# Transposing h with VectorE blocks and sixteen SBUF transfers instead of TensorE, for three of eight batches

### What is the reference?

```python
h = jnp.maximum(_layernorm(x), 0.0)
q, k, v = (h @ W + b for each of Wq, Wk, Wv)          # heads of 64
scores = einsum(q, k) / 8 + (1 - adj) * -1e9
x = x + softmax(scores) @ v @ Wo + bo
h = jnp.maximum(_layernorm(x), 0.0)
x = x + einsum('nm,bmd->bnd', adj, h) @ W1 + b1
```

### Which lines change?

For batches 5, 6 and 7 (n >= 5) TensorE's `turn_h` is left out. VectorE normalises h already in the last step (c = 3) of batch n-2, instead of c = 0 of batch n-1, and then transposes each 128x512 tile within blocks of 32 by 32 into a new buffer `h_blocks`. Sixteen SBUF-to-SBUF transfers issued by SyncE move each block row and column (32 partitions x 8 pieces of 32 elements) to its place, into the space of h itself. ScalarE and VectorE make hT's parts from there, in the same place of their order as before, and ScalarE waits for all sixteen transfers and for the last q and k product that reads the old hT. TensorE's `scores` of c = 2 no longer waits for the drain of the transposed h.

```diff
--- before.py
+++ after.py
@@ -105,6 +105,10 @@
         xr = sb("xr", [P, RING, NT, D])
         adjn = xr[:, RING - 1, 0, :].rearrange("p (t m) -> p t m", t=NT)
         h = sb("h", [P, NT, D])
+
+        QUAD = 32
+        h_blocks = sb("h_blocks", [P, DC, NT, P])
+        h_turned = h[:, :, :].rearrange("p t d -> p (t d)").rearrange("p (k n) -> p k n", n=N)
         hT = split_pair("hT", [P, DC, N])
 
         K_HI, K_LO, Q_HI, Q_LO = range(4)
@@ -197,6 +201,9 @@
         stats2, mv2_ready, rs2_ready, z_ready, xb_ready = (sem(n) for n in ("stats2", "mv2_ready", "rs2_ready", "z_ready", "xb_ready"))
         h_first_ready, nm1_ready, nm2_ready = sem("h_first_ready"), sem("nm1_ready"), sem("nm2_ready")
         h2_hi_done, h2_ready = sem("h2_hi_done"), sem("h2_ready")
+        h_blocks_ready, h_turned_ready = sem("h_blocks_ready"), sem("h_turned_ready")
+        FIRST_BY_BLOCKS = 5
+        QUADS = P // QUAD
 
         def f32(ap):
             return ap.bitcast(F32)
@@ -282,6 +289,15 @@
                 sp.wait_ge(drained["w1"], b * NT + NT)
                 sp.dma_start(out[b].rearrange("(t p) d -> p t d", p=P), xr[:, b % RING, :, :]).then_inc(x_stored[b % RING], 16)
 
+            def turn_blocks(n):
+
+                sp.wait_ge(h_blocks_ready, (n - FIRST_BY_BLOCKS + 1) * NT)
+                for a in range(QUADS):
+                    for q in range(QUADS):
+                        source = h_blocks[a * QUAD:(a + 1) * QUAD, :, :, q * QUAD:(q + 1) * QUAD].rearrange("p k t j -> p (k t) j")
+                        to = h_turned[q * QUAD:(q + 1) * QUAD, :, :].rearrange("p k (t m) -> p (k t) m", t=NT)[:, :, a * QUAD:(a + 1) * QUAD]
+                        sp.dma_start(to, source).then_inc(h_turned_ready, 16)
+
             load_w_after("wo", "wq")
             load_w_after("w1", "wk")
             load_x(3)
@@ -292,6 +308,8 @@
                     sp.wait_ge(mask_ready, 1)
                     sp.wait_ge(filled["adj"], 2)
                     load_x(RING - 1)
+                if c == 3 and FIRST_BY_BLOCKS <= i + 2 < NB:
+                    turn_blocks(i + 2)
                 if c == 0 and i >= 3:
                     store_out(i - 3)
                 if c == 0 and i >= 3 and i - 3 + RING < NB:
@@ -428,7 +446,12 @@
 
             def hi_of(kind, n, part):
                 acc = banks_of(kind, n)[part]
-                act.wait_ge(filled[kind], filled_count(kind, n, part))
+                if kind == "ht" and n >= FIRST_BY_BLOCKS:
+                    act.wait_ge(h_turned_ready, (n - FIRST_BY_BLOCKS + 1) * QUADS * QUADS * 16)
+
+                    act.wait_ge(filled["qk"], count_of(n * PAIRS - 1, 1))
+                else:
+                    act.wait_ge(filled[kind], filled_count(kind, n, part))
                 if kind == "qk":
                     c, ring = n % PAIRS, n % 2
                     if n >= 2:
@@ -443,6 +466,8 @@
                     act.activation(v[:, n % 2, part, :, 0, :], acc[:, :].rearrange("p (h d) -> p h d", h=H), ACT.Copy).then_inc(hi_done[kind], 1)
                 elif kind == "ht" and n == 0:
                     act.activation(flat(hT[0][:, chunks_of(part), :]), acc[:, :], ACT.Relu).then_inc(hi_done[kind], 1)
+                elif kind == "ht" and n >= FIRST_BY_BLOCKS:
+                    act.activation(hT[0][:, chunks_of(part), :], h_turned[:, chunks_of(part), :], ACT.Relu).then_inc(hi_done[kind], 1)
                 elif kind == "ht":
                     act.activation(tokens_from(hT_of(n)[0], part), turned(acc[:, :]), ACT.Relu).then_inc(hi_done[kind], 1)
                 elif kind == "adj":
@@ -620,6 +645,8 @@
                        f32(v[:, n % 2, part, :, 0, :]), drained[kind])
                 elif kind == "ht" and n == 0:
                     lo(flat(hT[1][:, chunks_of(part), :]), acc[:, :], flat(f32(hT[0][:, chunks_of(part), :])), drained[kind], op0=ALU.max)
+                elif kind == "ht" and n >= FIRST_BY_BLOCKS:
+                    lo(hT[1][:, chunks_of(part), :], h_turned[:, chunks_of(part), :], f32(hT[0][:, chunks_of(part), :]), drained[kind], op0=ALU.max)
                 elif kind == "ht":
                     lo(tokens_from(hT_of(n)[1], part), turned(acc[:, :]), f32(tokens_from(hT_of(n)[0], part)), drained[kind], op0=ALU.max)
                 elif kind == "adj":
@@ -740,7 +767,16 @@
                     drain_both("y", NB - 3)
                 if 1 <= g and g + 2 <= LAST:
                     drain_both("qk", g + 2)
-                if c == 0 and 1 <= i and i + 1 < NB:
+                if c == 3 and FIRST_BY_BLOCKS <= i + 2 < NB:
+                    n = i + 2
+                    normalise(h, xr[:, n % RING, :, :], mv1, rs1, rs1_ready, h_ready, n)
+                    if n > FIRST_BY_BLOCKS:
+
+                        dve.wait_ge(h_turned_ready, (n - FIRST_BY_BLOCKS) * QUADS * QUADS * 16)
+                    for t in range(NT):
+                        dve.wait_ge(h_ready, n * NT + t + 1)
+                        dve.transpose(h_blocks[:, :, t, :], h[:, t, :].rearrange("p (k m) -> p k m", k=DC)).then_inc(h_blocks_ready, 1)
+                if c == 0 and 1 <= i and i + 1 < FIRST_BY_BLOCKS:
                     normalise(h, xr[:, (i + 1) % RING, :, :], mv1, rs1, rs1_ready, h_ready, i + 1)
                 if g == LAST:
                     normalise(z, xr[:, (i - 1) % RING, :, :], mv2, rs2, rs2_ready, z_ready, i - 1)
@@ -948,7 +984,7 @@
                 pe.wait_ge(drained["qk"], count_of(g, 1))
                 if g >= 1:
                     pe.wait_ge(logit_ready, g * 2 * NT)
-                if g % PAIRS == 2 and g // PAIRS + 1 < NB:
+                if g % PAIRS == 2 and g // PAIRS + 1 < FIRST_BY_BLOCKS:
 
                     pe.wait_ge(drained["ht"], count_of(g // PAIRS + 1, 1))
                 if g == 3:
@@ -1053,7 +1089,7 @@
                 if g == 2:
                     turn_adj()
                 qk_phase(g + 2, 1, ALL_K[1:])
-                if c == 1 and i + 1 < NB:
+                if c == 1 and i + 1 < FIRST_BY_BLOCKS:
 
                     turn_h(i + 1)
                 product_phase(g, 1)
```

### What did one profiled run look like?

The page is one execution under the profiler, slowest core; times in us unless marked ns, Lnnn a source line. Parts: engine busy times, 40 slices in busy tenths (PEclk is TensorE's granted clock), DMA queues, the critical chain, the costliest instruction groups (busy, mean ns, idle before and its releaser), DMA issues.

```text
span 341.9 us, 11027 instructions; the slowest of 8 cores (340.0 to 341.9 us)
## 1 busy us (share of the span) xinstructions
PE 334.4 (98%) x4575; PEld 307.0 (90%) x4575; DVE 239.9 (70%) x693; ACT 221.9 (65%) x582; POOL 180.8 (53%) x214
## 2 busy tenths in 40 slices
PE   8989999999999999999999999999999999999996
PEld 8879999999889889999889989898989998999885
DVE  3777868788679665886469766587567764668663
ACT  3777877777877476674766667575666756775440
POOL 2264756665498426373294732765254642874341
DMA  6946700000001030001200011000100001000103
GB/s 179 240 169 130 274 4 2 2 2 4 2 2 33 2 126 2 2 3 52 75 0 3 4 69 57 2 2 3 64 2 2 2 3 63 3 2 2 61 2 123
DMA packets 10953, 15.12 MB, mean 44 GB/s; under 512 B 652, under 2 KB 5272, under 8 KB 10904
## 3 DMA queue, kind: packets, MB, share of 16 engines
q1 hardware_dynamic: 10744, 13.90, 12.8%
q0 software_dynamic: 160, 0.52, 1.0%
HBM read 10.23 MB, written 4.19 MB: 42 GB/s over the span
## 4 chain that ended last, share of the span: by engine, by line
PE 86%; DVE 3%; DMA 3%; SPq 2%; POOL 2%; ACT 2%; issue 2%; POOLq 0%; DVEq 0%; ACTq 0%
PE dense L875 35%; PE dense L819 24%; PE probT L980 9%; PE score L961 7%; PE probT L943 4%; DMA xr<-L_gnn_Wv 3%; PE dense L1102 2%; PE score L1102 1%; PE dense L890 1%; SPq L252 1%; PE dense L1119 1%; PE score L927 1%; POOL prob L380 1%; DVE pT_lo L569 1%; SPq L262 1%
## 5 line engine op out<-in xcount | busy, mean ns | idle before, releaser
L380 POOL TENSOR_TENSOR prob<-prob,rtotal 128x512 f32<-128x512 f32 x64 | 65.8, 1041 | 68.7 <-DVE rtotal L640 68.7
L523 ACT ACTIVATE prob<-logit,low 128x256 f32<-128x256 f32 x128 | 64.2, 503 | 26.7 <-DVE low L692 24.8
L819 PE MATMUL dense<-hT_hi,wq_hi 64*128 64x256 f32 x208 | 58.1, 279 | 0.3
L819 PE MATMUL dense<-hT_hi,wk_hi 64*128 64x256 f32 x208 | 58.1, 279 | 0.0
L819 PE MATMUL dense<-hT_hi,wq_lo 64*128 64x256 f32 x208 | 57.7, 277 | 0.0
L819 PE MATMUL dense<-hT_hi,wk_lo 64*128 64x256 f32 x208 | 57.7, 277 | 0.0
L819 PE MATMUL dense<-hT_lo,wk_hi 64*128 64x256 f32 x208 | 57.6, 277 | 0.0
L819 PE MATMUL dense<-hT_lo,wq_hi 64*128 64x256 f32 x208 | 57.6, 277 | 0.0
L658 DVE SCALAR_TENSOR_TENSOR omain<-probT,bias_cols,orest 64x256 f32<-64x256 f32 x64 | 30.6, 478 | 35.0 <-ACT orest L466 33.9
L343 POOL TENSOR_TENSOR oT_lo<-omain,oT_hi 128x256 fp32r<-128x256 f32 x32 | 23.6, 739 | 58.5 <-ACT oT_hi L470 58.5
L692 DVE CUSTOM_DVE_ANT_0 logit<-score,mask 128x256 f32<-128x256 f32 x128 | 48.7, 419 | 6.2 <-PE score L961 6.2
(11 more groups left out here) (198 smaller groups left out, 1086.8 us busy)
## 6 DMA issues: line engine op xcount, KB each, us to landing
xr<-x SPq DMA_DIRECT2D x7, 512.0 KB, 3.8
out<-xr SPq DMA_DIRECT2D x7, 512.0 KB, 3.0
stage<-L_gnn_Wq SPq DMA_DIRECT2D x4, 256.0 KB, 6.0
stage<-L_gnn_Wk SPq DMA_DIRECT2D x4, 256.0 KB, 6.3
xr<-L_gnn_Wv SPq DMA_DIRECT2D x2, 512.0 KB, 8.3
stage<-L_gnn_Wo SPq DMA_DIRECT2D x4, 256.0 KB, 6.7
stage<-L_gnn_weight SPq DMA_DIRECT2D x4, 256.0 KB, 8.5
xr<-x SPq DMA_DIRECT2D x2, 256.0 KB, 2.9
```

Source lines behind the costliest of these rows:

```text
L380: pool.tensor_tensor(prob[:, e, :, :], prob[:, e, :, :], rtotal[:, e * NT:(e + 1) * NT].unsqueeze(2).to_broadcast((P, NT, N)), ALU.mult).t ...
L523: act.activation(prob[:, e, t, :], logit[:, e, t, :], ACT.Exp, bias=low[:, k:k + 1], scale=-1.0, accum_out=total[:, k:k + 1]).then_inc(exp ...
L819: mm = pe.matmul(accs[part][:, 0:N], (wq, wk)[part][s][own, k, cols(c)], hT_of(n // PAIRS)[m][own, k, :], start=(phase == 0 and k == 0 and ...
```

### What were the times without the change?

| | |
|---|---|
| median of 3 runs | 342.78 us (342.61 to 342.92) |
| the profiled execution, its own time | 343.65 us |
| span of the slowest core in it | 341.9 us |
| spans of the 8 cores | 340.0 to 341.9 us |
| granted TensorE clock | 0.999 to 1.0 of full speed |
| busy PE / DVE / ACT / POOL | 98% / 70% / 65% / 53% |
| chain that ended last | PE 86%, DVE 3%, DMA 3%, the rest 2% or less each |

### Faster or slower?

About level: a run takes 0.4% less time than it did.

The changed kernel took 341.40 us (median of 9 runs, 341.12 to 342.26) against 342.78 us for the kernel before (median of 9 runs, 342.57 to 344.00). The ratio is 0.996, 95% interval 0.9946 to 0.9974: faster by 0.4%, 1.4 us. The profiled execution took 341.14 us, its cores' spans were 338.6 to 339.4 us at a granted clock of 0.999 to 1.0. The medians of the two dies were 338.9 and 338.8 us, before 340.6 us for both.

A forecast was written before the change was run, and what follows sets the result against it. The prediction took TensorE, busy 334.4 of 341.9 us, to bound the kernel. Only the dropped groups counted, the other work fitting in slack: 342.8 - 1.4 = 341.4 us, range 340.9 to 343.2.

The forecast's parts named there:

- TensorE's share: TensorE, batches 5 to 7: three of seven groups of 16 transposes taken out, 0.46 us each, 1.4 us in all.
- The slack of VectorE: VectorE, last step: 1.41 us gap overfilled by 0.8 us, w1 drained near 161.05, 0.3 to 0.4 us before the V product.
- the milder way to a slower kernel: VectorE: a transpose of 1.1 us instead of 0.6 stalls the V product 0.6 us three times, near 343.2 us; slower overall 0.20.
- The transfers: SyncE's queue: 4096 pieces of 128 bytes, bound 16.7 us, perhaps 8 to 10; sixteen issues at 0.38 us, 6 us.
- The store and the load behind the transfers: SyncE's queue: store moves from 160.29 to some 7 us later, the load too, still far ahead of x's next statistics.
- The evictions of hT: hT's two evictions stay, wait for the last QK product instead of the group behind it, and come about 0.5 us sooner.
- The strongest way to the other side: Dear pieces or serial transfers over 1 us each: hT 3 us late beyond slack in three batches, about 350 us; slower overall 0.20.

### Why was the prediction right, and where its numbers were off?

The main cause of the outcome: TensorE sets the time, and each group of sixteen transposes that it no longer makes gives back 0.52 to 0.55 us. With all the added work of VectorE and the transfers kept and only TensorE's three groups put back, the kernel took as long as before (ratio 1.0004, 0.9987 to 1.0021), and the steps with them went from 10.66 to 11.21 us again. With the groups out and the added work left out too, a batch took 39.80 us, with it 39.77 to 39.79: the added work was free where it stood. That the forecast of 341.4 us met the median to a tenth is luck: several of its terms were off, as follows, and none by enough to make TensorE wait.

- TensorE's share. The prediction took 0.46 us for a group, from its start to the start of the product behind it, three times 1.4 us. The measured change was 1.4 us (341.40 against 342.78, ratio 0.9946 to 0.9974). The term itself was 0.09 us short: the first row of the product behind the transposes took 0.32 us to the next start instead of 0.23. By the steps, counted from the scores of one step to those of the next, the three are 1.6 us, which the interval holds.
- The slack of VectorE. The v product of step c = 0 needs the bank that VectorE's drain of w1 frees. The prediction had this drain end 0.3 to 0.4 us ahead of it, TensorE unaffected. TensorE was unaffected, but only 0.17 us was left, and of that 0.12 us could be used: the two transposes took 1.22 us to the next start, as estimated, but the normalisation took 1.33 us in its new place instead of 1.00. There its first instruction ran beside one of GpSimd's and took 0.94 us, where in the old place, with GpSimd idle, it took 0.54; no run moved this overlap by itself. With each transpose made twice the drain came 1.50 us later, the v product 1.38 us later, three times, and the kernel took 1.0073 of the time before (1.0058 to 1.0088). That is the milder way to a slower kernel that the prediction named, a longer transpose that makes the v product wait. VectorE's share of 72% did not show how little was left at this place.
- The transfers. The prediction bounded the data by 65 ns a packet, 16.7 us, guessed 8 to 10, and put the issues at 0.38 us each, 6 us. The size of both was wrong. SyncE took 11.8 to 12.4 us for sixteen issues, up to 0.78 us each in the mean (0.6 us for most, 2.3 us for the longest). The packets were cheap: 13,056 more of them raised the queue's share from 12.8% of 341.9 us to 16.4% of 339.4 us, times 16 engines 191 us, so 15 ns each and 4 us per engine and batch. (Against the kernel with the transposes and transfers left out, whose queue share was 13.6% with the same packets as before, it is 12 ns.) The issues set the time, not the packets. In the first of the three batches the transfers had landed at 172.88 and were needed at 176.49, so 3.6 us were left where the prediction, with 8 to 10 us from 159.8 on and hT's parts due at 177.5, left 8 us or more. Over the three batches and eight cores 1.7 to 5.4 us were left.
- The store and the load behind the transfers. The prediction let the store come some 7 us later. Counted from the scores of the same step it came 12.3 us later and the load of x 11 us later, both behind the sixteen issues; nothing in these batches waited for either.
- The evictions of hT. The prediction had them come about 0.5 us sooner, since they no longer wait for TensorE's group. From the scores of the same step ScalarE's part started 0.44 us sooner, but VectorE's ended 0.06 us later than before, since it took 1.76 us instead of 1.29. The room up to the first use of hT fell from 1.97 to 1.35 us.
- The strongest way to the other side that the prediction named, transfers so late that hT stalls TensorE (about 350 us), did not come. In the tightest place it would have taken 1.7 us more before ScalarE had to wait for a transfer at all. On packets of 128 bytes the Trainium skill (DMA: Bandwidth & Descriptors, "Why small descriptors are slow (HBM only)") says that transfers between SBUF and SBUF do not suffer the penalty that small ones pay at the main memory (HBM). The trace agrees only in part: such a packet took 13.6 ns in the mean of its 12,288 records, little beside the 65 ns of the mean packet before, but per byte that is 0.11 ns against 0.05. No run here moves such packets to or from HBM.
- What the prediction did not look at was where the operands lie. hT's low part is now made from two operands in SBUF and took 679 to 1178 ns (median 920) where with one operand in PSUM it took 680 to 692. It delayed TensorE nowhere in the three batches: in the first of them hT was ready at 178.91 and used at 180.26.

How far this carries: with five batches the new way instead of three, no gain is resolved (0.9984, 0.9968 to 1.0001). Four of them gained 0.5 us each, and the earliest, in steps of 8 us, lost 1.9 us. By the steps 1.36 us of it came where VectorE's gap was 0.65 us instead of 1.41 and the drain that the next product needs came late. Most of the rest came in the step of the dropped group: TensorE waited there for GpSimd's probabilities, which had no slack, so that dropping the group gave nothing, and which took 0.4 us longer beside VectorE's SBUF operands. No run separates the two. With four batches, the earliest left out, the kernel took 0.9942 of the time before (0.9928 to 0.9957).

### What carries over to other kernels?

When one engine has no gaps, price a removed group from its own start to the second instruction behind it, and then look for the place, not the share, where the engine that takes over has a gap: here a gap of 1.41 us with 1.16 us of margin behind it took 2.55 us of moved and new work with 0.12 us to spare, and in shorter steps, where the gap was 0.65 us and GpSimd's result had no slack either, a batch lost 1.9 us. Count small transfers by their issues on the issuing engine first, and by bytes or packets after that. A change repeated per batch should be put only in the batches whose steps have that gap; the steps of each batch in the trace tell which.

### What did the runs show of the hardware?

- An issue of 32 KB in 256 pieces of 128 bytes held SyncE's queue for 0.6 us mostly, up to 2.3 us, where an issue of 512 KB in pieces of 2 KB held it for 0.38 us (0.60 us right behind the sixteen). Sixteen in a row took 12.4 us, 0.78 us each. A transfer landed 2.0 us after its issue (median; 1.9 to 3.6).
- A packet of 128 bytes between SBUF and SBUF took 13.6 ns of a DMA engine in the mean of its records, against 65 ns for the mean packet of 1.3 KB before. Per byte the small ones cost twice as much.
- VectorE transposed 128x512 float32 in blocks of 32 by 32 in 0.68 us (664 to 699 ns), 0.61 us from start to start in the mean.

```profile
L778 DVE STREAM_TRANSPOSE h_blocks<-h x6: 664/681/699, 157.7 to 238.0; 128x512 f32<-128x512 f32 x6
L299 SPq DMA_DIRECT2D h<-h_blocks x48: 591/611/2266, 159.1 to 250.5; - x48
```

- A VectorE instruction with two SBUF operands and a GpSimd instruction do not run freely beside each other. In the changed kernel hT_lo starts while GpSimd adds to xr (until 177.76) and its pair takes 1.76 us instead of 1.29; with five batches the pair took 2.19 us beside GpSimd's probabilities, which took 2.48 instead of 2.05 us.

```profile
177.15 1.76 DVE L594 SCALAR_TENSOR_TENSOR hT_lo<-h,hT_hi 128x512 fp32r<-128x512 f32 x2 [0.30 <-ACT hT_hi L470]
```

```profile
175.23 2.53 POOL L367 TENSOR_TENSOR xr<-xr,obias 128x512 f32<-128x512 f32 x2
```

GpSimd's add, which had started first, took 2.53 us, as in the kernel before (2.54); VectorE, second, lost 0.47 us. With one operand in PSUM neither lost anything: in the kernel before the pair took 1.29 us and GpSimd's probabilities beside it 2.05 us. The Trainium skill (SBUF — State Buffer, "SBUF: two separate sides") describes the pair of ports that the two share as an exclusive lock, where the one that starts first holds it for its whole instruction and the other waits, and counts a VectorE instruction with two SBUF inputs, beside a GpSimd instruction that reads SBUF, among those that need it. The traces agree: only the later one lost time here, with no overlap hT_lo took 677 to 679 ns, and with five batches GpSimd's second instruction, which started 0.16 us behind VectorE's, took 1.48 us instead of 1.05.
